# Two adjacency layers: small inputs in the rows of x, first-pass sums copied bank by bank, last output chunk in two column halves

**Profiler page.** One profiled execution on the slowest core, in us unless ns is written; L12 is line 12 of the kernel. 1 busy time (PEld: TensorE's weight loads), 2 busy tenths in 40 slices (PEclk: granted clock), 3 DMA queues, 4 the chain that ended last, 5 costly groups with the idle time before them and its releaser, 6 DMA issues.

```text
span 676.1 us, 17581 instructions
## 1 busy us (share of the span) xinstructions
PE 656.2 (97%) x7432; PEld 387.0 (57%) x7432; DVE 462.7 (68%) x493; ACT 369.3 (55%) x516; POOL 25.0 (4%) x59
## 2 busy tenths in 40 slices
PE   8999999999999999799999999999999999999995
PEld 5665555555545555577765555666566666465552
DVE  5989999999999998423346462864624615768884
ACT  2465656666656575776667666231411412677772
POOL 2101000000101000000000000000000000000000
PEclk9999999999999999999999999999999999999998
DMA  8999999999999999799999999999999997835401
GB/s 363 423 421 412 420 416 418 409 400 427 393 428 385 428 403 424 274 338 380 382 377 354 362 357 379 401 409 372 412 417 403 409 407 306 311 116 197 158 1 78
DMA packets 32689, 239.51 MB, mean 354 GB/s; under 512 B 3328, under 2 KB 3712, under 8 KB 11904
## 3 DMA queue, kind: packets, MB, share of 16 engines
q1 hardware_dynamic: 29040, 225.59, 83.7%
q10 hardware_dynamic: 3600, 13.20, 4.8%
HBM read 224.35 MB, written 14.42 MB: 353 GB/s over the span
## 4 chain that ended last, share of the span: by engine, by line
PE 85%; DMA 5%; DVE 4%; ACT 3%; issue 1%; ACTq 0%; DVEq 0%
PE psum L514 23%; PE psum L653 23%; PE psum L628 18%; PE psum L546 8%; DMA w_spill<-stage 4%; PE psum L673 4%; PE psum L678 4%; PE psum L543 4%; DMA low<-small 1%; DVE halves L946 1%; PE psum L606 1%; DVE halves L934 1%; DVE halves L1048 1%; ACT stage L848 1%; ACT w_bytes L774 1%
## 5 line engine op out<-in xcount | busy, mean ns | idle before, releaser
L653 PE MATMUL psum<-adj,t 128*64 128x256 f32 x1600 | 207.3, 379 | 0.0
L774 ACT ACTIVATE w_bytes<-psum,odd 128x512 f32 (+1 forms) x200 | 129.5, 685 | 88.9 <-PE psum L546 87.2
L514 PE MATMUL psum<-adj,e_now 128*64 128x512 f32 x640 | 170.2, 593 | 0.1
L653 PEld LDWEIGHTS psum<-adj,t 128*64 128x64 f32 x1600 | 116.3, 137 | 58.1 <-issue 0.5
L946 DVE TENSOR_TENSOR_SCAN halves<-halves 128x1280 bf16<-128x1280 bf16 x48 | 137.0, 2854 | 1.7
L628 PE MATMUL psum<-halves,hi_mid 128*64 128x512 bf16 x800 | 100.2, 380 | 1.4 <-DVE halves L1048 1.2
L1056 DVE TENSOR_SCALAR halves<-adj 128x2560 bf16<-128x2560 f32 x32 | 47.6, 1494 | 77.4 <-DMA adj<-adj_cols 60.0
L543 PEld LDWEIGHTS psum<-minus_ident,halves 128*64 128x64 bf16 x960 | 58.0, 110 | 21.8 <-issue 17.6
L546 PEld LDWEIGHTS psum<-big_ident,halves 128*64 128x64 bf16 x960 | 56.3, 110 | 22.9 <-issue 22.2
L628 PEld LDWEIGHTS psum<-halves,hi_mid 128*64 128x64 bf16 x800 | 44.9, 110 | 37.6 <-issue 2.7
L543 PE MATMUL psum<-minus_ident,halves 128*64 128x128 bf16 x960 | 65.3, 219 | 0.3 <-DVE halves L946 0.3
(11 more groups left out here) (89 smaller groups left out, 583.4 us busy)
## 6 DMA issues: line engine op xcount, KB each, us to landing
adj<-adj_cols SPq DMA_DIRECT2D x80, 1280.0 KB, 8.2
adj<-adj_rows SPq DMA_DIRECT2D x64, 1280.0 KB, 9.8
t<-adj_rows SPq DMA_DIRECT2D x16, 1280.0 KB, 10.1
adj<-w_spill SPq DMA_DIRECT2D x8, 1280.0 KB, 6.1
w_spill<-hi_mid ACTq DMA_DIRECT2D x8, 640.0 KB, 8.5
w_spill<-stage ACTq DMA_DIRECT2D x8, 640.0 KB, 9.0
adj<-row_spill SPq DMA_DIRECT2D x2, 1280.0 KB, 7.2
w_bytes<-x_cols SPq DMA_DIRECT2D x1, 1280.0 KB, 6.0
```

Of the source, the lines that this page charges most:

```text
L514: last = nc.tensor.matmul(bank(c // 2)[low_row:low_row + D, :], e_now[:, r, :], a_slot(j % A_RING)[:, k * CHUNK:(k + 1) * CHUNK], start=fi ...
L653: last = nc.tensor.matmul(h_of(s)[upper * D:(upper + 1) * D, :], t[:, block, :], adj[:, tile % RING, at + c0:at + c1], start=block == 0, s ...
L774: nc.scalar.activation(to, bank(turn_bank(i, n, last_tile)), ACT.Relu, bias=odd[:, int(SINGLE[half]):int(SINGLE[half]) + 1])\
```

**Starting point.**

| | before |
|---|---|
| time, median of 3 | 678.23 us |
| the profiled execution: its own time | 678.01 us |
| its span | 676.1 us |
| TensorE (PE) busy | 656.2 us, 97% |
| VectorE (DVE) busy | 462.7 us, 68% |
| ScalarE (ACT) busy | 369.3 us, 55% |
| HBM traffic | 239.51 MB, 353 GB/s over the span |
| granted TensorE clock | 0.997 |
| 24 to 262 us (first pass): PE busy, DMA share | 237.11 of 238 us, 1.00 |
| 262 to 286 us (between the passes): PE, ACT busy | 18.81, 18.74 of 24 us |
| 655 to 676 us (end): PE busy | 13.89 of 21 us |
| x: issue to landing | 0.82 us, 6.0 us |
| tile 4 of the first pass: issue to landing | 3.56 us, 20.1 us |
| last store: issue to landing | 1.7 us |

**Reference program.**

```python
e = concat([par_u[0] * par_u[1] * (diag_u[:, None] * x[:2048] @ W_u) + x[:2048],
            par_i[0] * par_i[1] * (diag_i[:, None] * x[2048:] @ W_i) + x[2048:]])
h = adj @ (adj.T @ e)
x = layernorm(x + layernorm(h) * gamma + beta + x)        # layer 0

mask = adj != 0
rank = cumsum(mask, axis=1)
deg = rank[:, -1:]
k = minimum(deg, 100)
pos = rank - (deg - k)
w = mask * where(pos > 0, 0.5 ** (k - pos), 0)
x = layernorm(x + w @ (x @ weight) + bias)                # layer 1
```

**Modification.**

- The input "small" (W, diag, par) is no longer a transfer of its own on ScalarE's queue: it becomes the first 172 columns of x's rows, and these are loaded in two transfers, the first with the small inputs and the columns of groups 0 and 1. Seven warm-up matmuls instead of twelve.
- In the last body of the first pass ScalarE copies each bank of sums when its last matmul has signalled, between the row bytes that it writes. The last two row-byte writes of row tile 4 and the five of row tile 5 come behind the copies of t.
- In the first tile of the second pass TensorE runs the float32 matmuls of four of the five blocks first, each ahead of a turn of row tile 5, and then the ranks.
- The last chunk of layer 1 is worked off as two halves of 256 columns, each of four units of ten blocks, and each with its own finish: the copied sums are the stationary operand of the product with the weight, so the rows come out turned, and the bias is added to x's rows ahead of it. The store of the last chunk is in two parts.

```diff
-ORDER += [unit for unit in ((jc, (k + UNITS // 2) % UNITS) for jc in range(RESIDENT, CHUNKS) for k in range(UNITS))
+ORDER += [unit for unit in ((jc, (k + UNITS // 2) % UNITS) for jc in range(RESIDENT, CHUNKS - 1) for k in range(UNITS))
           if unit not in LATE]
+
+
+LAST = CHUNKS - 1
+QUARTERS = 4
+ORDER += [(LAST, QUARTERS * side + part) for side in range(2) for part in (2, 3, 0, 1)]
+OUTPUTS = CHUNKS + 1
...
     jc, g = ORDER[u]
+    if jc == LAST:
+        return 2 * (jc - RESIDENT) + (g % QUARTERS < 2)
...
+def complete(o):
+
+
+    if o >= LAST:
+        return max(u for u, (c, g) in enumerate(ORDER) if c == LAST and g // QUARTERS == o - LAST)
+    return max(u for u, (c, _) in enumerate(ORDER) if c == o)
...
-WARM = 12
+WARM = 7
+X_FIRST = 2
+SMALL = 2 * D + BLOCKS + 4
...
+def steps_ahead(o):
+
+    return LAST_STEPS * o - max(0, o - LAST)
...
-        xT = w_bytes[:, 0:2 * N].bitcast(F32)
-
-        head = low[:, 0:6, :].rearrange("p six d -> p (six d)").bitcast(F32)
+        head = w_bytes[:, 0:4 * SMALL + 2 * N].bitcast(F32)
+        xT = head[:, SMALL:]
         w0, nodes, pars = head[:, 0:2 * D], head[:, 2 * D:2 * D + BLOCKS], head[:, 2 * D + BLOCKS:2 * D + BLOCKS + 4]
...
+        def last_bank(side):
+
+            return bank(LAST - RESIDENT - 1 + side)[:, side * HALF:(side + 1) * HALF]
...
+            rows = adj[:, load_of(u) % RING, :].bitcast(U8)
+            if jc == LAST:
+                side, part = g // QUARTERS, g % 2
+                return rows[:, 2 * part * WIDE:2 * (part + 1) * WIDE].rearrange("p (b c) -> p b c", b=2 * UNIT)[
+                    :, :, side * HALF:(side + 1) * HALF]
+            return rows[:, g % 4 * WIDE:(g % 4 + 1) * WIDE]
...
+            if ORDER[u][0] == LAST:
+                return to.rearrange("p (b c) -> p b c", b=2 * UNIT)
             return to.rearrange("p (q r) -> p q r", q=PER_CHUNK) if ORDER[u][0] < RANKED else to
...
-            sp.dma_start(xT, x_cols).then_inc(xT_in, 16)
+            first = SMALL + X_FIRST * E_GROUP * P
+            for i, (a, b) in enumerate(((0, first), (first, SMALL + N // 2))):
+                sp.dma_start(head[:, a:b], x_cols[:, a:b]).then_inc(xT_in[i], 16)
             for s in range(A_RING):
...
 
-            parts = ((0, CHUNKS - 1), (CHUNKS - 1, CHUNKS))
-            for a, b in parts:
-                sp.wait_ge(last_step, LAST_STEPS * b)
-                rows = slice(a * PER_CHUNK, b * PER_CHUNK)
-                sp.dma_start(out[:, rows, :], X[:, rows, :]).then_inc(stored, 16)
+            parts = ((0, LAST * PER_CHUNK, LAST), (LAST * PER_CHUNK, BLOCKS - 2, LAST + 1), (BLOCKS - 2, BLOCKS, OUTPUTS))
+            for a, b, outputs in parts:
+                sp.wait_ge(last_step, steps_ahead(outputs))
+                sp.dma_start(out[:, a:b, :], X[:, a:b, :]).then_inc(stored, 16)
             sp.wait_ge(stored, 16 * len(parts))
 
...
-            pe.wait_ge(head_in, 16)
-            pe.wait_ge(xT_in, 16)
             for k in range(E_GROUPS):
+                if k in (0, X_FIRST):
+                    pe.wait_ge(xT_in[k // X_FIRST], 16)
                 if k >= 2:
 
...
+                    elif final and r == BODY_ROWS - 1 and c % 2:
+                        last.then_inc(t_summed, 1)
 
                     if c % 2:
                         for m, n in inserts.get(UNIT * r + c // 2, ()):
...
+            def last_rows(side):
+
+                pe.wait_ge(yT_copied, LAST + side + 1)
+
+                pe.wait_ge(last_step, steps_ahead(LAST + side - 1) + 1)
+                for r in range(HALF // P):
+                    at = side * HALF + r * P
+                    last = nc.tensor.matmul(bank(TURN_BANK)[:, r * D:(r + 1) * D], hT[:, at:at + P], w1[:, :],
+                                            start=True, stop=True)
+                last.then_inc(o_turned, 1)
+
...
+            def last_weights_times_x(g, place, first):
+
+                side, part = g // QUARTERS, g % QUARTERS
+                out_bank = last_bank(side)
+                for n in range(3 * 2 * UNIT):
+                    third, b = n // (2 * UNIT), n % (2 * UNIT)
+                    block = 2 * UNIT * part + b
+                    rows = low[:, block, :] if third == 2 else hi_mid[:, block, third * D:(third + 1) * D]
+                    upper = n % 2
+                    last = nc.tensor.matmul(out_bank[upper * D:(upper + 1) * D, :], rows,
+                                            slot((place + 3) % RING)[:, b * HALF:(b + 1) * HALF], start=first and n < 2,
+                                            stop=part == 1 and n >= 3 * 2 * UNIT - 2, skip_group_check=True)
+                last.then_inc(w_used, 1)
...
             def unit_c(u):
                 nonlocal chunks_ready
                 jc, g = ORDER[u]
+                if jc == LAST:
+                    if g % QUARTERS == 2:
+
+                        pe.wait_ge(yT_copied, LAST - RESIDENT + g // QUARTERS)
+                    pe.wait_ge(w_by_act if u % 2 else w_by_dve, u // 2 + 1)
+                    last_weights_times_x(g, u % 4, g % QUARTERS == 2)
+                    return
                 if rows_ready(g) > chunks_ready:
...
                     tile_in(tile)
+                    if tile == 0:
+
+                        pe.wait_ge(t_made, CHUNKS // 2)
+                        for i in range(UNIT):
+                            if i < UNIT - 1:
+                                adj_times_t(i % 2, i // 2, 0, i * CHUNK)
+                            turn_rows(BODIES - 1, 5, i, last_tile=True)
                     pe.wait_ge(masks_made, tile + 1)
-                    if tile == 0:
-
-                        pe.wait_ge(t_made, CHUNKS // 2)
                     for i in range(UNIT):
                         k = UNIT * n + i
                         ranks_of(pair, k)
-                        last = adj_times_t(2 * pair + k % 2, k // 2, tile, i * CHUNK)
+                        if tile or i == UNIT - 1:
+                            last = adj_times_t(2 * pair + k % 2, k // 2, tile, i * CHUNK)
                         if i == UNIT - 1:
                             last.then_inc(tiles_used, 1)
-                        if tile == 0:
-                            turn_rows(BODIES - 1, 5, i, last_tile=True)
                     if pair and n == 0:
...
                         turn_z(jc)
+                for h in range(2):
+                    if u == finish(LAST + h):
+                        last_rows(h)
 
 
         @block.scalar
         def _(act):
 
-            nc.scalar.dma_start(head[:, 0:2 * D + BLOCKS + 4], small).then_inc(head_in, 16)
             nc.scalar.preload_act_table_set("sqrt_and_others")
 
...
                 write_row_bytes(body, range(-2, 4))
-            for i in range(-2, 5):
+            for i in range(-2, 3):
                 for n in range(TURNS):
                     write_row_byte(BODIES - 1, i, n)
-            act.wait_ge(tiles_used, A_TILES)
             for k in range(CHUNKS // 2):
+                if k < CHUNKS // 2 - 1:
+                    write_row_byte(BODIES - 1, 3 + 2 * k // TURNS, 2 * k % TURNS)
+                    write_row_byte(BODIES - 1, 3 + (2 * k + 1) // TURNS, (2 * k + 1) % TURNS)
+                    act.wait_ge(t_summed, k + 1)
+                else:
+                    act.wait_ge(tiles_used, A_TILES)
                 nc.scalar.activation(tT[:, k * CHUNK:(k + 1) * CHUNK], bank(k), ACT.Copy).then_inc(tT_copied, 1)
 
...
+            for n in range(TURNS - 2, TURNS):
+                write_row_byte(BODIES - 1, 4, n)
+            for n in range(TURNS):
+                write_row_byte(BODIES - 1, 5, n, last_tile=True)
...
-                    if at < TURNS:
-                        write_row_byte(BODIES - 1, 5, at, last_tile=True)
-                    if at == TURNS:
+                    if at == 0:
                         spill_row(SCAN_TILES - 1)
                     if at % GROUP == GROUP - 1:
...
+                for jc in range(OUTPUTS):
+                    if u == finish(jc) and jc >= LAST:
+
+                        act.wait_ge(w_used, complete(jc) + 1)
+                        act.wait_ge(o_turned, jc)
+                        h = jc - LAST
+                        nc.scalar.activation(hT[:, h * HALF:(h + 1) * HALF], last_bank(h), ACT.Copy)\
+                            .then_inc(yT_copied, 1)
+                    elif u == finish(jc):
 
                         act.wait_ge(w_used, complete(jc) + 1)
...
+            def last_half(side, part):
+
+                done = [0, 5][part]
+                rows = X[:, LAST * PER_CHUNK + 2 * side:LAST * PER_CHUNK + 2 * side + 2, :]
+                a, b_ = norm[0][:, 0:2, :], norm[1][:, 0:2, :]
+                total, scale = sums[:, 0, 0:2], rstd[:, 0, 0:2]
+
+                def wide(v):
+                    return v.unsqueeze(2).to_broadcast([P, 2, D])
+
+                def step(ins):
+                    nonlocal done
+                    ins.then_inc(last_step, 1)
+                    done += 1
```

(75 more changed lines are left out.)

**Forecast.** The prediction took TensorE, busy 97% of the span, to bound the kernel. Gains of 1.7 (start), 2.5 (between the passes) and 2.6 us (end) sum to 6.8 us, so 678.2 becomes 671.5 us, range 669.0 to 675.3.

**After the run.** About level: a run takes 0.32% less time than it did.

| | before | changed |
|---|---|---|
| time, median of 10 each | 677.01 us | 675.31 us |
| lowest and highest | 675.33, 679.0 | 672.54, 676.38 |
| ratio, with its 95% interval | | 0.9968 (0.9953 to 0.9983) |
| the profiled execution: its own time, its span | 678.01, 676.1 us | 673.04, 671.1 us |

The change brings 0.32%, 2.2 us by the ratio, where 6.8 us (to 671.5) were forecast; the time lies just above the stated range. The profiled execution of the changed kernel is one of its two fastest: the other eight took 675.1 us or more. A profile shows one execution, so its difference of 5.0 us in span is not the difference of the kernels.

The account below looks back on a forecast made before the run.

Parts of the forecast that it names:

- 1.7 us at the start: Start of the kernel: fewer warm-ups and x in two transfers end the projection 2.0 us sooner, of which 1.7 us count.
- 2.5 us between the passes: Between first and second pass: four of five sum copies run under the matmuls, so t is ready 2.5 us earlier.
- 2.6 us at the end: After the last matmul: half the columns, one product for product, copy and turning, no bias step; 2.6 us less.
- The plan to lose 0.3 us for late tiles: Start: adjacency tile 4 landed only about 2 us before its use, so 1.7 us were counted of the projection's 2.0.
- The rival named: First pass held by its transfers, both early gains swallowed, only the end left: 675.6 us; chance 0.10 for within 0.5%.
- The steps up to the second pass: Between the passes: turning starts near 270.1 us and t is ready near 273.4, where the second pass began at 275.94.
- the old stop of 1.63 us before the second tile: First tile of the second pass: this stop takes up ScalarE's seven late row copies, so the 2.5 us stay.
- matmuls of 256 columns cost half of those of 512: Last chunk's halves: matmuls with half the columns take half the time each; no separate gain or loss was summed.
- the end of seven at 4.9 us: Start: the seven remaining warm-up matmuls end at about 2.08 + 7/12 x 4.75 = 4.9 us.

**Why the prediction was wrong.**

The forecast was 671.5 us (669.0 to 675.3), 6.8 us below the kernel before, from three gains: 1.7 us at the start, 2.5 us between the passes, 2.6 us at the end. Measured were 675.31 us and a ratio of 0.9968, so 2.2 us. The direction was right and the size was three times too large.

**The main cause: the start, with seven warm-up matmuls.** The start was to bring 1.7 us and cost 1.2 us or more instead; that is 2.9 of the 4.6 us that are missing. The forecast took five of the twelve warm-up matmuls ahead of the projection as idle time that could be cut, since they ran only until the inputs landed, and gave the projection the speed that it had before. With seven, TensorE's clock rose from 1.2 to 2.4 GHz too late in three of six profiles. In a second profile of the changed kernel (678.0 us) the four matmuls of a projection block took 0.64 us up to the last block at 15.37 us, where they take 0.39 us at the full clock. The first pass began at 16.04 us instead of 14.49 in the kernel before, and was 4.1 us behind the first profile (673.04 us) at its fifth adjacency tile. The record of the granted clock begins there only at 20.7 us. With twelve warm-ups and all else as changed the kernel took 673.5 us (ratio 0.9951), in a spread of 2.6 us; with seven in the kernel before, and nothing else changed, it took 681.24 us (ratio 1.0062, 1.005 to 1.0075). So seven instead of twelve cost the changed kernel 1.2 us by the ratios (0.9968 less 0.9951, of 677) and 1.8 us by the medians. The intervals of these two ratios overlap; but all 14 executions of the changed kernel with twelve warm-ups, with the new start or the old, took at most 674.44 us, and eight of ten with seven took 675.08 or more. The kernel before had medians of 677.01, 676.8 and 676.43 us beside these three.

**The start again: an early first pass brings at most 0.3 us.** Even where the clock rose in time, the lead was lost at the fourth adjacency tile. In the first profile of the changed kernel the first pass began 1.14 us early, TensorE waited for that tile until 20.38 us, and at the fifth tile it was 0.27 us ahead (25.08 against 25.35 us). In a kernel that began the first pass 1.86 us early the fourth tile let TensorE go on at 20.68 us, after a wait of 1.11 us, and nothing was left at the fifth. In the kernel before TensorE reached the fourth tile at about 20.7 us, as it landed. The forecast looked at the tile after it, which landed 20.1 us after its issue at 3.56 us, so 1.7 us before its use, and not at this one, which had no time to spare. The transfers of x and of four tiles move the same bytes in either form. With twelve warm-ups the changed start gives 673.5 us, and the old start with the rest as changed gives 673.54: no difference. The plan to lose 0.3 us for late tiles was the right thought with the wrong tile. The rival named, that transfers swallow the early gains, was right for this one.

**Between the passes: 2.5 us forecast, 2.9 to 0.9 found.** The steps up to the second pass were right: the copies ran under the matmuls, and t was ready 2.5 us earlier against the end of the first pass. The sentence that the old stop of 1.63 us before the second tile takes up ScalarE's later work held too: the first tile took 6.9 us with no stop behind it, where in the kernel before it took 5.6 and the stop. With twelve warm-ups the time from VectorE's first mask behind the first pass to TensorE's second tile fell from 11.60 to 8.72 us, by 2.9. What the forecast left out is another wait of the mask of the second tile. In the kernel before that mask waited for TensorE's last turns, until 281.60 us, and this hid a transfer that landed at 279.3 us. With the turns done earlier, VectorE waited 7.63 us for that transfer, the layer 1 weight, which landed 11.1 us after its issue, queued behind four column tiles; the stop stayed at 1.82 us and only about 0.9 us were won. With that wait moved to the first use of the weight, the second tile started at 279.86 instead of 281.74 us and the stop was gone. Where the weight landed in 8.9 us, in three profiles with the wait in its place, no stop appeared. So the term was right, or a little small, in some executions and held a third of its size in others.

The Trainium skill (DMA: Bandwidth & Descriptors, Queues, rings and completion order) says that on each DMA engine descriptors are consumed in ring order. The trace fits it: 32 KB took 11.1 us behind four tiles of 1.28 MB.

**The end: 2.6 us forecast, 2.6 us found behind the last matmul, 1.4 us in all.** The chain got shorter as forecast, and matmuls of 256 columns cost half of those of 512 (ten in 0.55 us against 1.08). The sum left out what the halves add while TensorE is busy. The first half's product stands in the stream of the last chunk (0.66 us of matmuls at 661.35 us), and the chunk took 15.0 instead of 14.1 us; the bias added ahead holds VectorE for 0.42 us before a conversion that TensorE then waits for 0.64 instead of 0.31 us. From TensorE's first layer 1 matmul behind the second pass to the end of the span it is 98.4 to 98.5 us in all seven profiles with the halves and 99.8 us in all three with the last chunk whole: 1.4 us. By time, the changed kernel with the last chunk whole again took 676.14 us, ratio 0.9986 against 0.9968: 1.2 us.

**What came on top: 2.0 us in the rank stage, not forecast.** In the second pass TensorE computes ranks beside h. Between 330 and 455 us it stood 2.0 us for ScalarE, which waited for spilled bytes to land, in both profiles with the old passage between the passes (the kernel before, and the same with seven warm-ups). In the eight profiles with the new passage it stood 0 to 0.6 us. So by these ten profiles the gain goes with the change and is not chance; without it the change would have fallen further short.

**What stays open.** Which part of the new passage takes that wait away (the order in the first tile, or the row bytes written later) wasn't tried apart. Why the clock rose early in three profiles with seven warm-ups and late in three stays open, and how often it does; the eight slower executions of the changed kernel have no profile. Nor was the fourth tile made to land earlier with a sure clock: the kernel that loaded a quarter of the first tile had seven warm-ups, and its profiled execution held the low clock. Its four fastest executions (669.67 to 670.73 us) lie 1.8 us or more below the changed kernel's fastest, which fits the tile as the limit but doesn't show it. The terms read from single profiles do not add up to the medians either: with twelve warm-ups they give 4.3 to 6.3 us (0.9 to 2.9 between the passes, 2.0 and 1.4), where the medians show 3.3. Executions differ elsewhere too; in the kernel with the old start TensorE waited 1.8 us for adjacency tiles near the end of the first pass, and the profile of the kernel before is of an execution 1.0 us above its median.

**To carry to other kernels.**

Warm-up matmuls are not idle time to be cut to the landing of the inputs: keep them until the clock has risen in many executions, and look at the spread of the times before reading one profile. When a start is moved earlier, list the landing of every tile that follows with the time at which it is needed; the first without slack ends the gain. When a wait is taken away, ask which other condition of the same instruction comes next, small transfers behind large ones above all.

**What the runs showed of the hardware.**

- In the twelve warm-ups a matmul of 512 columns started every 0.427 us (1.2 GHz) until the clock rose. It rose at 6.1 to 6.5 us in all four profiles with twelve warm-ups. In the six with seven, where the warm-ups end at 5.25 us and matmuls of 64 columns follow (at 7.05 us in the kernel before), it rose at 5.0, 5.7 and 6.7 us, and at 17.9, 20.7 and 21.2 us. In those last three the projection's matmuls kept TensorE busy without a gap for over 10 us, and the clock stayed at 1.2 GHz meanwhile; why is open.
- The forecast shared out the 4.75 us of the twelve warm-ups evenly and put the end of seven at 4.9 us. They ended at 5.25 us, since seven run wholly at the lower clock.
- The Trainium skill (TensorE: Matmul & The Clock Gate, "Wait — 56ns, not 53.3ns?") gives 426.7 ns from start to start for 512 columns at 1.2 GHz and 215.7 ns at 2.4 GHz; the 0.427 us here agrees with the first.
- The profile's clock row reads full speed in the first slice even where the clock was low, since the record begins with the rise. The durations of equal matmuls show it: 0.64 against 0.39 us.
